# One feed-forward block by groups of tokens, a bias table scaled on another engine, and norms taken one group later, in a four-layer transformer kernel

## The chip, the cores and the metric

The kernel runs on one core of one Trainium2 chip. The metric is the device time of one execution in microseconds (us), lower being better. The core has five engines that run their own instruction streams and meet only through semaphores: TensorE (PE, with its weight loads shown apart as PEld), VectorE (DVE), ScalarE (ACT), GpSimd (POOL) and SyncE (SP, which here only issues DMAs).

## The reference, cut to what matters

The input x is (2, 1024, 128). Four layers follow each other; in each, x = norm(x + attention(x)) and then x = norm(x + feed_forward(x)), all in float32. The parts that the change touches are these:

```python
# layer 0, feed-forward: W_up (128 x 512) and W_down (512 x 128) are dense weights with butterflies folded in
h = gelu(x @ W_up + bias_h)                  # exact gelu
x = layernorm(x + h @ W_down + b_con + down_bias)
# layer 1, attention: 16 heads; a bias that depends on the distance is added to the scores
bias = -p[head] * log(1 + a[head] * |i - j|)
# layer 1, feed-forward: two local-attention layers; the second ends with
h = layernorm(shift_token(x)) @ w1 + b1;  a, g = split(h)
x = layernorm(x0 + x + (a * gelu(g)) @ w2 + b2)
```

## The kernel before

Tokens lie on the 128 partitions in 16 tiles of 128, kept in `x_tok`; four tiles are a group (NG = 4 groups of 512 tokens). `xT` is the transposed copy, channels on partitions, which TensorE needs as an operand.
**The first feed-forward** (`l0_ffn`, `feed_forward`). A small first block turns the down weights with TensorE (L987), turns the bias row with four 1-column matmuls (L991) and has VectorE copy and add them (L998, L1001). The second block loops over the two batch rows with `Fori`. In one turn, TensorE makes the hidden activations of two groups, 8 matmuls of 512 columns (L1034), in a ring of two PSUM banks: matmul n waits for the gelu n-2. ScalarE applies gelu (L1065). TensorE then does the down matmuls of both groups (L1044), and after each group's 16 adds the output bias by four more matmuls of `ones` with a two-row bias (L1048). VectorE does the norm of a group at once (class `Norm`: residual add L228, statistics L240 and L243, variance L245; ScalarE takes the root, L273; VectorE scales, L261, and copies to `x_tok`, L268). TensorE transposes the normed group (L281), and ScalarE stores it to `xT` (L287). The second turn begins when the first is done on each engine.

**The lead block of the first attention of layer 1** (`l1_attention`, the first `nc.Block()`). TensorE projects q and k (L1260) and v (L1263). For each x of 0 to 3 VectorE multiplies by the two rope tables (`lead_vector`, L1272 and L1275: first the product that must cross partitions, whose end is `rotated`, then the other). SP waits for `rotated` and issues four DMAs that move it across partitions (`lead_sync`, L1285); GpSimd waits for them and adds the two products (`lead_pool`, L1298). `lead_vector(x)` waits for GpSimd's add of x-2. After its 16 crossings SP issues the nine loads of the local layers' weights (`f1.load`, L1686 and L1654 to L1661). ScalarE meanwhile makes the bias table of the first pair of heads in 8 pieces of 480 columns: a logarithm (L1312) and a scaling by a per-partition factor (L1319) for each, and at its end copies v (L1289).

**The end of the second local layer** (`local_layer` with `last` true, behind the loop over tiles). For each group g TensorE makes three hidden pieces (`hidden`, L1868, two matmuls of 512 columns each, in two PSUM slots), a transpose of the normed input of the next group (`turn_h`, L1878), and the down matmuls of the group before (`down`, L1889, 24 entries). ScalarE does gelu of each piece (L2163), the bias and scale of the transposed input (`take_h`, L2155), the root of the norm (L439) and the store to `xT` (L2171). VectorE multiplies the gate by the other half (`product`, L2045), adds the result of `down` to x (`add_down`, L2052), and norms: `vector_stats` (L429, L432, L434) and `vector_scale` (L445, L447). `turn_x` (L1904) transposes the normed group. The order is written out by hand in three loops over g, one for each engine.

Of the kernel before, what the change touches and what calls it, by code (L numbers as in the profile page):

```python
# [24 lines left out]
ds = bass.ds  # L25
# [93 lines left out]

class Kernel:  # L120
# [51 lines left out]

class Norm:

    DVE_STEPS = 13

    def __init__(self, k, ctx, name, per):
        self.k = k
        self.y_full = Signal(k.sem(name + "_y_full", ctx), per)
        self.y_free = Signal(k.sem(name + "_y_free", ctx), per)
        self.var_ready = Signal(k.sem(name + "_var_ready", ctx), per)
        self.root_ready = Signal(k.sem(name + "_root_ready", ctx), per)
        self.xn_ready = Signal(k.sem(name + "_xn_ready", ctx), per)
        self.turned = Signal(k.sem(name + "_turned", ctx), per)
        self.xT_ready = Signal(k.sem(name + "_xT_ready", ctx), per)
        self.passed = k.sem(name + "_passed", ctx)  # L190

    def start(self, pe, dve, act):
        if pe is not None:
            self.y_full.start(pe), self.turned.start(pe)
        if dve is not None:
            self.y_free.start(dve), self.var_ready.start(dve), self.xn_ready.start(dve)
        if act is not None:
            self.root_ready.start(act), self.xT_ready.start(act)

    def vector(self, dve, chain, it, e, slot, tile0, y, scale=None, normed=True, also=None, more=None,  # L200
               y_full=None, y_free=None, wait_y=True):

        self.vector_stats(dve, chain, it, e, slot, tile0, y, scale, normed, also, more, y_full, y_free, wait_y)
        self.vector_scale(dve, chain, it, e, slot, tile0, normed)

    def vector_pipelined(self, dve, chain, it, groups):

        for n in range(len(groups) + 1):
            if n < len(groups):  # L210
                args, more = groups[n]
                self.vector_stats(dve, chain, it, *args, **more)
            if n >= 1:
                args, more = groups[n - 1]
                self.vector_scale(dve, chain, it, *args[:3], normed=more.get("normed", True))

    def vector_stats(self, dve, chain, it, e, slot, tile0, y, scale=None, normed=True, also=None, more=None,
                     y_full=None, y_free=None, wait_y=True):

        k, nc = self.k, self.k.nc  # L220
        x = k.x_tok[:, ds(tile0 * C, 512)]
        res = k.res[:, slot, :]
        full, e_full = y_full or (self.y_full, e)
        free, e_free = y_free or (self.y_free, e)
        if wait_y:
            dve.wait_ge(full.sem, full.at(it, e_full))
        if scale is None:
            nc.vector.tensor_tensor(res, x, y, ALU.add).then_inc(free.sem, 1)  # L228
        else:
            nc.vector.scalar_tensor_tensor(res, y, scale, x, ALU.mult, ALU.add).then_inc(free.sem, 1)  # L230
        dve.wait_ge(free.sem, free.at(it, e_free))
        if also is not None:
            chain.step(nc.vector.tensor_tensor(res, res, also, ALU.add))
        if more is not None:
            more(res)
        if not normed:
            chain.step(nc.vector.tensor_scalar(x, res, 1.0, None, ALU.mult))
            return
        for i in range(GROUP):
            chain.done(nc.vector.bn_stats(k.stats[:, slot, i, :], res[:, i * C:(i + 1) * C]))  # L240
        chain.wait_apart(self.passed)
        for i in range(GROUP):
            chain.done(nc.vector.bn_aggr(k.mv[:, slot, i, :], k.stats[:, slot, i, :]))  # L243
        chain.wait()
        nc.vector.tensor_scalar(k.rstd[:, slot, 0, :], k.mv[:, slot, :, 1], EPS, None, ALU.add  # L245
                                ).then_inc(self.var_ready.sem, 1)

    def vector_scale(self, dve, chain, it, e, slot, tile0, normed=True):

        k, nc = self.k, self.k.nc  # L250
        x, res = k.x_tok[:, ds(tile0 * C, 512)], k.res[:, slot, :]
        if not normed:
            dve.wait_ge(self.turned.sem, self.turned.at(it, e - 2))
            nc.vector.tensor_scalar(k.xn[:, slot, :], res, 1.0, None, ALU.mult).then_inc(self.xn_ready.sem, 1)
            dve.wait_ge(self.xn_ready.sem, self.xn_ready.at(it, e))
            return
        dve.wait_ge(self.root_ready.sem, self.root_ready.at(it, e))
        chain.step(nc.vector.reciprocal(k.rstd[:, slot, 2, :], k.rstd[:, slot, 1, :]))
        dve.wait_ge(self.turned.sem, self.turned.at(it, e - 2))
        for i in range(GROUP):  # L260
            ins = nc.vector.tensor_scalar(k.xn[:, slot, i * C:(i + 1) * C], res[:, i * C:(i + 1) * C],  # L261
                                          k.mv[:, slot, i, 0:1], k.rstd[:, slot, 2, i:i + 1],
                                          ALU.subtract, ALU.mult)
            if i < GROUP - 1:
                chain.done(ins)
        ins.then_inc(self.xn_ready.sem, 1)
        dve.wait_ge(self.xn_ready.sem, self.xn_ready.at(it, e))
        chain.step(nc.vector.tensor_scalar(x, k.xn[:, slot, :], 1.0, None, ALU.mult))  # L268

    def scalar_root(self, act, it, e, slot):  # L270
        k = self.k
        act.wait_ge(self.var_ready.sem, self.var_ready.at(it, e))
        k.nc.scalar.activation(k.rstd[:, slot, 1, :], k.rstd[:, slot, 0, :], ACT.Sqrt  # L273
                               ).then_inc(self.root_ready.sem, 1)

    def tensor(self, pe, it, e, slot, bank):
        k = self.k
        pe.wait_ge(self.xn_ready.sem, self.xn_ready.at(it, e))
        pe.wait_ge(self.xT_ready.sem, self.xT_ready.at(it, e - 1))
        for i in range(GROUP):  # L280
            mm = pe.transpose(bank[:, i * P:(i + 1) * P], k.xn[:, slot, i * C:(i + 1) * C], k.ident[:, :])  # L281
        mm.then_inc(self.turned.sem, 1)

    def scalar_store(self, act, it, e, bank, col):
        k = self.k
        act.wait_ge(self.turned.sem, self.turned.at(it, e))
        k.nc.scalar.copy(k.xT[:, ds(col, 512)], bank[:, 0:512]).then_inc(self.xT_ready.sem, 1)  # L287
# [3086 lines left out]
```

## Time and profile before

| what | value |
|---|---|
| median of 3 runs | 2791.44 us (2787.14 to 2791.49) |
| the profiled execution's own time | 2789.14 us |
| its span | 2787.4 us |
| PE busy | 2510.4 us (90%) |
| DVE busy | 1808.1 us (65%) |
| ACT busy | 1544.2 us (55%) |
| POOL busy | 1249.6 us (45%) |
| mean granted clock of TensorE | 0.945 of full |

The profile is one execution. Busy times are sums over instructions; a matmul's end is modelled. [...] The time lies 1.7 us above the span, which begins at the first recorded instruction.

### The profile page before, as it was taken

How to read it: one execution, taken by the hardware profiler on the slowest of the kernel's cores; microseconds unless marked ns; L12 is line 12 of the kernel's file. 1: busy time of each engine (PE TensorE's matmuls, PEld its weight loads, DVE VectorE, ACT ScalarE, POOL GpSimd, SP SyncE). 2: the span in 40 equal slices, each digit the busy share in tenths (PEclk: the TensorE clock that was granted, in tenths of full speed). 3: DMA queues.
4: the chain of work that ended last, by engine and by line, in shares of the span. 5: the costliest groups of instructions: out<-in, count | busy, mean ns of one | idle time of the engine just before them, and what ended most of it. 6: DMA issues, size and time to landing. Idle time of an engine off the chain costs nothing. (4 is left out here: it accounts for less than half of the span.)

```text
span 2787.4 us, 52975 instructions
## 1 busy us (share of the span) xinstructions
PE 2510.4 (90%) x20724; PEld 1505.5 (54%) x20756; DVE 1808.1 (65%) x3331; ACT 1544.2 (55%) x2932; POOL 1249.6 (45%) x1635
## 2 busy tenths in 40 slices
PE   4877699999999999899798769998978999999998
PEld 3554477777777777666466523333532222236776
DVE  8784466776766776678478366665567888853333
ACT  3453466666666665566476446565224767664443
POOL 4572366766766666464154046664162333320000
PEclk6887799999999999999999879999987999999999
DMA  4000200100100100021011030010014000000000
GB/s 149 32 2 1 69 23 23 24 23 22 26 23 19 28 23 16 24 68 40 9 40 32 4 122 34 34 34 6 0 41 138 23 26 26 26 1 1 5 5 8
DMA packets 54012, 87.14 MB, mean 31 GB/s; under 512 B 18076, under 2 KB 23966, under 8 KB 52615
## 3 DMA queue, kind: packets, MB, share of 16 engines
q1 hardware_dynamic: 53768, 83.78, 10.3%
q8 instruction: 166, 2.72, 0.4%
q14 instruction: 78, 0.64, 0.1%
HBM read 46.19 MB, written 7.34 MB: 19 GB/s over the span
## 5 line engine op out<-in xcount | busy, mean ns | idle before, releaser
L1403 POOL TENSOR_TENSOR l_probs<-l_probs,l_row_inv 128x1024 f32<-128x1024 f32 x256 | 481.5, 1901 | 288.1 <-DVE l_row_inv L1514 288.1
L2701 ACT ACTIVATE l_probs_T<-bank 128x512 f32<-128x512 f32 (+3 forms) x896 | 439.5, 555 | 267.1 <-PE bank L2556 264.0
L2626 DVE TENSOR_REDUCE l_lowest<-bank 128x1 f32<-128x1024 f32 (+7 forms) x512 | 486.9, 984 | 154.6 <-PE bank L2538 80.9
L1526 DVE CUSTOM_DVE_ANT_0 l_probs<-bank,l_neg_bias 128x1024 f32<-128x1024 f32 x256 | 303.2, 1222 | 200.0 <-PE bank L1433 199.8
L1597 ACT COPY l_probsT<-bank 128x512 f32<-128x512 f32 x256 | 149.8, 586 | 297.8 <-PE bank L1450 297.8
L1587 ACT ACTIVATE l_probs<-l_probs,l_neg_max 128x1024 f32<-128x1024 f32 x256 | 292.7, 1146 | 13.2 <-DVE l_neg_max L1526 9.7
L2535 PE MATMUL bank<-l_k_rows,l_q_rows 72*128 72x512 bf16 (+2 forms) x896 | 270.3, 374 | 26.6 <-DMA l_q_rows<-l_parts_q 20.5
L2556 PE MATMUL bank<-l_q_rows,l_k_rows 120*128 120x512 bf16 (+3 forms) x896 | 261.1, 360 | 21.5 <-POOL l_q_rows L2461 18.5
L1450 PEld LDWEIGHTS bank<-ident,l_probs 128*128 128x128 f32 x2048 | 219.3, 141 | 102.4 <-POOL l_probs L1403 87.9
L1433 PE MATMUL bank<-l_k,l_q 64*128 64x512 f32 x1024 | 259.4, 626 | 10.3 <-DVEq L48 6.0
L2573 PE MATMUL bank<-l_probs_T,l_v_pair 128*32 128x512 f32 (+3 forms) x1792 | 251.3, 561 | 11.3 <-issue 4.3
L1450 PE MATMUL bank<-ident,l_probs 128*128 128x128 f32 x2048 | 254.9, 278 | 0.6 <-ACT l_probsT L1597 0.6
L1466 PE MATMUL bank<-l_probsT,l_v 128*64 128x128 f32 x4096 | 251.6, 276 | 0.0
L1466 PEld LDWEIGHTS bank<-l_probsT,l_v 128*64 128x64 f32 x4096 | 221.0, 137 | 52.1 <-ACT l_probsT L1597 43.4
L2535 PEld LDWEIGHTS bank<-l_k_rows,l_q_rows 72*128 72x128 bf16 x896 | 70.6, 98 | 265.0 <-DVE l_lowest L2626 113.2
L2461 POOL TENSOR_TENSOR l_q_rows<-l_low_turned,l_tile_rows 24x256 bf16<-24x256 f32 x256 | 156.3, 610 | 125.5 <-DVE l_low_turned L2632 107.0
L3169 ACT ACTIVATE f_hid<-bank,f_b 128x512 f32<-128x512 f32 x144 | 98.1, 687 | 131.0 <-PE bank L3125 130.8
L1538 DVE COPY l_probsT<-bank 128x512 f32<-128x512 f32 x256 | 163.6, 680 | 2.0 <-PE bank L1450 2.0
L2556 PEld LDWEIGHTS bank<-l_q_rows,l_k_rows 120*128 120x128 bf16 x896 | 80.8, 98 | 140.6 <-ACT l_probs_T L2701 53.3
L3137 PEld LDWEIGHTS bank<-f_w,f_hid 128*128 128x128 f32 x1152 | 136.8, 195 | 16.3 <-issue 16.3
L1433 PEld LDWEIGHTS bank<-l_k,l_q 64*128 64x128 f32 x1024 | 89.7, 189 | 97.0 <-issue 86.8
L3137 PE MATMUL bank<-f_w,f_hid 128*128 128x128 f32 x1152 | 137.1, 278 | 0.0
(367 smaller groups left out, 4107.9 us busy)
## 6 DMA issues: line engine op xcount, KB each, us to landing
l_rot_across<-l_rot SPq DMA_DIRECT2D x256, 64.0 KB, 2.0
l_k_rows<-l_parts_k SPq DMA_DIRECT2D x64, 144.0 KB
l_q_rows<-l_parts_q SPq DMA_DIRECT2D x192, 48.0 KB
f1l_v_skewed<-f1l_v SPq DMA_DIRECT2D x64, 130.0 KB, 2.4
f_coef<-in_L_up_weights SPq DMA_DIRECT2D x3, 1536.0 KB, 11.6
f_coef<-in_L_down_weights SPq DMA_DIRECT2D x9, 512.0 KB, 3.8
f_w<-in_L_w SPq DMA_DIRECT2D x2, 2304.0 KB, 16.1
l_parts_q<-l_parts SPq DMA_DIRECT2D x4, 768.0 KB, 4.2
```

The lines of the kernel that those rows point to most:

```text
L1403: nc.gpsimd.tensor_tensor(p, p, rinv[:, u:u + 1].broadcast_to([P, L]), ALU.mult).then_inc(p_full.sem, 1)
L1433: mm = pe.matmul(slots[j][:, i * 512:(i + 1) * 512], q[rows, b, n * P:(n + 1) * P], kr[rows, b, i * 512:(i + 1) * 512], start=True, stop=True)
L1450: mm = pe.transpose(t_bank[2 * j + half][:, c * P:(c + 1) * P], probs[:, n % RING, j, c0:c0 + P], k.ident[:, :])
L1466: mm = pe.matmul(o_bank[j * L1_D:(j + 1) * L1_D, c0:c0 + P], v[:, bv, t, j * L1_D:(j + 1) * L1_D], probsT[:, n % 2, j, t * P:(t + 1) * P], ...
L1526: nc.vector.tensor_tensor_reduce(probs[:, n % RING, j, :], slots[j][:, :], nbias[:, odd, j, c0:c0 + L], 1.0, HUGE, ALU.add, ALU.min, nmax[ ...
L1587: nc.scalar.activation(p, p, ACT.Exp, bias=nmax[:, u:u + 1], scale=-1.0, accum_out=rsum[:, u:u + 1]).then_inc(e_full.sem, 1)
L2535: mm = pe.matmul(slot[:, c0:c1], qs[0:ROWS, i, j, qt * P:(qt + 1) * P], ks[0:ROWS, i, j, c0:c1], start=True, stop=not causal or c1 <= last ...
L2556: pe.matmul(ring[bank][:, c0 - half * 512:512], ks[0:R_ROWS, i, j, kb * P:(kb + 1) * P], qs[0:R_ROWS, i, j, c0:(half + 1) * 512], start=Tr ...
L2573: mm = pe.matmul(acc_bank[32 * g:32 * g + 32, c0 - half * 512:512], vz[:, c, j, kb, :], pT[:, slot_of(p, step_of[j, kb]), c0:(half + 1) * ...
L2626: v_.tensor_reduce(low[:, j, 0, qt:qt + 1], s_slot[place["scores", p, n] % 2][:, 0:seen(qt)], AX.X, ALU.min).then_inc(s_free, 1)
L2701: nc.scalar.activation(pT[:, slot_of(t - 1, n), c0:c1], ring[bank][:, c0 - half * 512:512], ACT.Exp, scale=-1.0).then_inc(e_full, 1)
L3137: mm = pe.matmul(y[:, i * C:(i + 1) * C], hid[:, m % 2, c, i * P:(i + 1) * P], w.w2[:, e, c, :], start=c == 0 and i == 0, stop=c == CH - 1 ...
```

## The change

Three independent parts, and the removal of classes that nothing uses any more (`Norm`, `project_turned`).

1. `l0_ffn` becomes one block over four groups with no loop. The bias row is turned first and the down weights are turned behind the first group's hidden matmuls. The ring for hidden pieces has four banks. TensorE's order is written out. The output bias is added to `x_tok` by GpSimd ahead of the results, and the four bias matmuls of each group go. The norm is the class `TokenNorm` that the other stages use: it works in place on `x_tok` (no copy L268), and VectorE scales group g-1 after the statistics of group g.
2. In the lead block VectorE does the eight scalings of the first bias table, two ahead of each `lead_vector`; ScalarE keeps the logarithms.
3. At the end of the second local layer the statistics of group g-1 move behind the group's three products, the scaling of group g-2 moves behind `add_down(g-1)`, ScalarE's root moves behind its third gelu and its store behind `take_h`, and TensorE's `turn_x` moves behind `turn_h`.

```diff
 def l0_ffn(k, mats):
...
+            c.step(g_.tensor_tensor(bias_y[:, 0, :], bias_y[:, 0, :], bias_y[:, 1, :], ALU.add))
+            for g in range(NG):
+                x = group(g).rearrange("p (t c) -> p t c", c=C)
+                g_.tensor_tensor(x, x, bias_y[:, 0:1, :].broadcast_to([P, GROUP, C]), ALU.add).then_inc(based, 1)
...
+            def rise(g):
+                for c in range(CH):
+                    n = CH * g + c
+                    need(pe, h_ready, n - 3)
+                    pe.matmul(bank(n), up[:, 1, c * P:(c + 1) * P], k.xT[:, xcol(g):xcol(g) + 512], start=True, stop=True
+                              ).then_inc(h_full, 1)
...
+            def fall(g):
+                need(pe, y_added, g - 1)
+                pe.wait_ge(down_ready, 1)
+                for c in range(CH):
+                    pe.wait_ge(h_ready, CH * g + c + 1)
+                    for i in range(GROUP):
+                        mm = pe.matmul(...)
+                mm.then_inc(y_full, 1)
...
+            mm.then_inc(bias_turned, 1)
+            rise(0)
+            for c in range(CH):
+                mm = pe.transpose(k.ps_turned[0][:, c * P:(c + 1) * P], down[:, 1, c * P:(c + 1) * P], k.ident[:, :])
+            mm.then_inc(down_turned, 1)
+            rise(1)
+            fall(0)
+            rise(2)
+            fall(1)
+            pe.wait_ge(bias_ready, 1)
+            norm.tensor(pe, 0)
+            rise(3)
+            fall(2)
+            norm.tensor(pe, 1)
+            fall(3)
+            norm.tensor(pe, 2)
+            norm.tensor(pe, 3)
...
         @block.scalar
+            act.wait_ge(bias_ready, 1)
+            for g in range(NG):
+                for c in range(CH):
...                  # gelu of piece CH * g + c
+                if g >= 2:
+                    norm.scalar_root(act, g - 2)
+                if g == 3:
+                    norm.scalar_store(act, 0)
+            norm.scalar_root(act, 2)
+            norm.scalar_store(act, 1)
+            norm.scalar_root(act, 3)
+            norm.scalar_store(act, 2)
+            norm.scalar_store(act, 3)
...
         @block.vector
+            for g in range(NG):
+                dve.wait_ge(y_full, g + 1)
+                dve.wait_ge(based, g + 1)
+                v_.tensor_tensor(group(g), group(g), k.ps_out[g % 2][:, :], ALU.add).then_inc(y_added, 1)
+                dve.wait_ge(y_added, g + 1)
+                norm.vector_stats(own, g)
+                if g >= 1:
+                    norm.vector_scale(dve, own, g - 1)
+            norm.vector_scale(dve, own, NG - 1)
```

```diff
+                        def first_table(n):
+                            dve.wait_ge(logs.sem, logs.at(0, n))
+                            c0 = (n // 2) * PIECE
+                            nc.vector.tensor_scalar(nbias[:, 0, n % 2, c0:c0 + PIECE], logs_[:, n % 2, :],
+                                                    cols[:, 2 + n % 2:3 + n % 2], None, ALU.mult
+                                                    ).then_inc(bias_ready.sem, 1)
                         for x in range(4):
+                            first_table(2 * x)
+                            first_table(2 * x + 1)
                             dve.wait_ge(first_full, x + 1)
                             lead_vector(dve, 0, 0, x, slots[x % 2], first_free)
...
-                        for n in range(PIECES + 1):
-                            if n < PIECES:
-                                logarithm(act, 0, n)
-                            if n >= 1:
-                                table(act, 0, 0, n - 1)
+                        for n in range(PIECES):
+                            logarithm(act, 0, n)
```

```diff
 # TensorE, g = 1 to 3
                 hidden(g, 0)
-                if last and g >= 2:
-                    turn_x(g - 2)
                 down(g - 1)
                 hidden(g, 1)
                 if g + 1 < NG:
                     turn_h(g + 1)
+                if last and g >= 2:
+                    turn_x(g - 2)
                 hidden(g, 2)
 # VectorE
                 product(F1_CHUNKS * g)
                 if g == 1:
                     stats_of(NG - 1)
+                add_down(g - 1)
                 if last and g >= 2:
                     norm.vector_scale(dve, c, g - 2)
-                add_down(g - 1)          # held the statistics of g - 1 too
                 product(F1_CHUNKS * g + 1)
                 product(F1_CHUNKS * g + 2)
+                if last:
+                    last_stats(g - 1)
...
-            if last:
-                norm.vector_scale(dve, c, NG - 2)
             add_down(NG - 1)
             if last:
+                last_stats(NG - 1)
+                norm.vector_scale(dve, c, NG - 2)
                 norm.vector_scale(dve, c, NG - 1)
 # ScalarE
                 gelu(F1_CHUNKS * g)
-                if last and g >= 2:
-                    store(g - 2)
                 gelu(F1_CHUNKS * g + 1)
                 if g == 1:
                     rstd_of(NG - 1)
+                if g + 1 < NG:
+                    take_h(g + 1)
+                if last and g >= 2:
+                    store(g - 2)
+                gelu(F1_CHUNKS * g + 2)
                 if last:
                     norm.scalar_root(act, g - 1)
-                if g + 1 < NG:
-                    take_h(g + 1)
-                gelu(F1_CHUNKS * g + 2)
```

## Rows read from the trace of the kernel before

**Rows 1.** Windows of the three stages: length, busy per engine (instructions), PEclk, DMA, GB/s.
```profile
239.40:294.40 55.00, 45.01 (x220) 30.43 (x220) 16.18 (x66) 19.09 (x28) 0.00 (x0) 0.81 0.00 1
294.40:313.60 19.20, 10.93 (x24) 5.73 (x24) 5.16 (x8) 12.59 (x19) 5.68 (x10) 0.59 0.41 117
1556.60:1608.10 51.50, 31.66 (x121) 21.28 (x119) 21.94 (x81) 21.44 (x29) 5.00 (x4) 0.80 0.00 1
```
**Rows 2.** Timeline of PE, first feed-forward: start, length, engine, line, instruction, idle before.
```profile
240.49 1.86 PE L991 MATMUL bank<-ones,f_up_bias_row 1*128 1x1 f32 x8
244.11 10.24 PE L1034 MATMUL bank<-xT,f_up 128*128 x16 [1.75 <-ACTq L48]
254.18 3.73 PE L1044 MATMUL bank<-f_w_down,f_hid 128*128 128x128 f32 x32
257.85 1.15 PE L1048 MATMUL bank<-f_bias_y,ones 2*128 2x128 f32 x8
268.08 1.11 PE L281 MATMUL bank<-ident,x_new 128*128 128x128 f32 x4 [3.64 <-DVE x_new L261]
```
**Rows 3.** Windows: the granted clock around idle stretches, columns as in rows 1.
```profile
264.50:268.00 3.50, 0.00 (x0) 0.00 (x0) 2.89 (x15) 0.69 (x2) 0.00 (x0) 0.80 0.01 2
273.00:274.00 1.00, 1.00 (x3) 0.38 (x2) 0.00 (x0) 0.37 (x2) 0.00 (x0) 0.80 0.00 0
1585.00:1587.00 2.00, 2.00 (x10) 2.00 (x11) 0.00 (x0) 0.58 (x1) 0.00 (x0) 0.50 0.03 8
```
**Rows 4.** Timeline of the last norm in the local layer: VectorE, then ScalarE's last store.
```profile
1602.42 0.69 DVE L2052 TENSOR_TENSOR x_tok<-x_tok,bank 128x512 f32<-128x512 f32 x1 [3.37 <-PE bank L1889]
...
1605.12 1.11 DVE L447 TENSOR_SCALAR x_tok<-x_tok,f1l1n_mean_var,f1l1n_rstd 128x128 f32<-128x128 f32 x4
...
1607.46 0.58 ACT L2171 COPY xT<-bank 128x512 f32<-128x512 f32 x1 [2.11 <-PE bank L1904]
```
**Rows 5.** Timeline of the lead block: VectorE, SP's queue, GpSimd.
```profile
296.63 1.29 DVE L1272 SCALAR_TENSOR_TENSOR l_rot<-bank,l_rope 128x512 f32<-128x512 f32 x2 [3.81 <-PE bank L1260]
...
297.35 11.18 SPq L1285 DMA_DIRECT2D l_rot_across<-l_rot  x16
...
304.01 1.27 POOL L1298 TENSOR_TENSOR l_q<-l_rot,l_rot_across 128x512 f32<-128x512 f32 x1 [1.26 <-DMA l_rot_across<-l_rot]
...
312.62 0.45 SPq L1661 DMA_DIRECT2D f1w_b<-in_L_ffn_b  x1
```
**Rows 6.** VectorE's scaling of 1024 columns (by form: sum, mean ns), ScalarE's logarithms (timeline).
```profile
L1139 DVE TENSOR_SCALAR l_rope<-l_turns,l_freq 128x1024 f32<-128x1024 f32 x1 | 0.7, 749 | 0.0
...
296.03 1.28 ACT L1312 ACTIVATE l_logs<-l_dist,l_bias_cols 128x480 f32<-128x480 f32 x2
```
**Rows 7.** Timeline: a VectorE instruction on 4 columns beside one of GpSimd.
```profile
1561.86 0.51 DVE L434 TENSOR_SCALAR f1l1n_rstd<-f1l1n_mean_var 128x4 f32<-128x4 f32 x1
...
1561.09 1.26 POOL L1825 TENSOR_TENSOR x_tok<-x_tok,f1w_b 128x512 f32<-128x512 f32 x1
```
**Rows 8.** Timeline of PE, end of the second local layer.
```profile
1551.52 2.94 PE L1889 MATMUL bank<-f1w_w,f1l_hid 128*128 128x128 f32 x24
...
1563.99 3.47 PE L1868 MATMUL bank<-x_new,f1w_w 128*128 128x512 f32 x4 [5.66 <-ACT x_new L2155]
...
1580.07 1.95 PE L1868 MATMUL bank<-x_new,f1w_w 128*128 128x512 f32 x4 [0.90 <-ACT x_new L2155]
...
1585.75 5.33 PE L1889 MATMUL bank<-f1w_w,f1l_hid 128*128 128x128 f32 x24
```
**Rows 9.** Timeline of ScalarE and of one product of VectorE there.
```profile
1561.68 1.28 ACT L439 ACT_TABLE_LOAD   x1
...
1563.09 0.76 ACT L2155 ACTIVATE x_new<-bank,f1w_cols 128x512 f32<-128x512 f32 x1
...
1577.06 0.69 ACT L2163 ACTIVATE residual<-bank,f1w_cols 128x512 f32<-128x512 f32 x1 [5.08 <-PE bank L1868]
...
1568.22 0.75 DVE L2045 SCALAR_TENSOR_TENSOR f1l_hid<-bank,f1w_cols,residual 128x512 f32<-128x512 f32 x1 [0.58 <-ACT residual L2163]
```

More of the change, by code:

```diff
@@ L169, in xcol @@
     return (g // 2) * XB + PAD + (g % 2) * 512
[L174 to L212, printed above, removed]
-            if n >= 1:
[L214 to L287, printed above, removed]
@@ new lines, in l0_ffn, with _ @@
+        h_full, h_ready, y_full, y_added, based, own_s, own_pool = (sem(n) for n in (
+            "h_full", "h_ready", "y_full", "y_added", "x_and_bias", "own_dve", "own_pool"))
+        norm = TokenNorm(k, ctx, "f0n")
+        block = ctx.enter_context(nc.Block())
+        group = lambda g: k.x_tok[:, g * 512:(g + 1) * 512]
+        bank = lambda n: k.ps_all[:, (n % 4) * 512:(n % 4 + 1) * 512]
+        @block.sync
+        def _(sp):
+            sp.dma_start(up_bias[:, :], d["L0_up_bias"]).then_inc(loaded, 16)
+            for i in range(2):
+                sp.dma_start(bias_y[:, i, :], d["L0_y_bias"][i, :].partition_broadcast(P)).then_inc(loaded, 16)
@@ new lines, in _ @@
+            for g in range(NG):
+                for c in range(CH):
+                    n = CH * g + c
+                    act.wait_ge(h_full, n + 1)
+                    if c == 0:
+                        need(act, y_full, g - 1)
+                    nc.scalar.activation(hid[:, g % 2, c, :], bank(n), ACT.Gelu, bias=bias_h[:, c:c + 1]
+                                         ).then_inc(h_ready, 1)
+                if g >= 2:
+                    norm.scalar_root(act, g - 2)
+                if g == 3:
+                    norm.scalar_store(act, 0)
@@ L1072, in _ @@
+            norm.scalar_root(act, 2)
[3 more added lines that the diff above has]
+            norm.scalar_store(act, 3)
+            act.wait_ge(norm.xT_ready, NG)
         @block.vector
         def _(dve):
-            norm.start(None, dve, None)
-            own.start(dve)
-            with dve.Fori(0, B) as b:
-                chain = Chain(dve, own, b)
-                for g in range(HALVES):
-                    norm.vector(dve, chain, b, g, g, b * TPB + g * GROUP, k.ps_out[g][:, :])
-                chain.close()
+            v_ = nc.vector
@@ new lines, in _ @@
+            own = Count(dve, own_s)
+            dve.wait_ge(loaded, 48)
+            dve.wait_ge(bias_turned, 1)
+            v_.tensor_tensor(bias_h[:, :], k.ps_turned[1][:, 0:CH], up_bias[:, :], ALU.add).then_inc(bias_ready, 1)
+            dve.wait_ge(down_turned, 1)
+            v_.tensor_copy(w_down[:, :, :], k.ps_turned[0][:, :].rearrange("p (c e) -> p c e", e=C)).then_inc(down_ready, 1)
+            for g in range(NG):
[6 more added lines that the diff above has]
+                    norm.vector_scale(dve, own, g - 1)
```

165 lines of the change are left out of this document (24 added, 141 removed).

## The prediction

> **What bounds the kernel now.** I read the busy table first: TensorE is busy for 90% of the span, so there is little slack in the long stages, and none of them is touched. The page's chain covers only the last layer. 
>
> **Part 1, the first feed-forward.** Removed: four sets of bias matmuls, 4 x 1.15 = 4.6 us [rows 2]; the seam between blocks (TensorE ends the bias turn at 242.35 and starts hidden matmuls at 244.11, 1.75 us); the second pass's start. Added: nothing on TensorE. GpSimd's adds (four of 512 columns at about 1.27, by the one like it in [rows 5]) follow loads issued at the block's start and end by about 248, 6 us before the first result: no cost; even 4 us later they would be hidden.
>
> Now in order. The bias turn takes 1.86 us from 239.4, to 241.3. [...] With the clock back about 246 they end at 247.1, the turn of the down weights (1.11 at half clock, [rows 2]; about 0.6 at full) at 247.8, rise(1) at 251.2, fall(0) (16 matmuls in 32 entries, 3.73 us, [rows 2]) at 255.0, rise(2) at 258.4, fall(1) at 262.1. The gelus (0.69 each, [rows 9]) keep pace in four banks.
>
> Next in TensorE's queue stands the transpose of group 0. It waits for scale(0), and VectorE does that only behind add and statistics of group 1, which wait for fall(1). From add to the end of a scale is 1602.42 to 1606.23, 3.8 us [rows 4]; the root is ready here, so 3.6, plus 0.2 of hand-over: TensorE stands 3.8 us, with rise(3) queued behind the wait. The same wait comes behind fall(2) (transpose 1, fall(3) queued behind it) and behind fall(3). So: 265.9; transposes 0.7; rise(3) with two of four matmuls at half clock 5.1, 271.7; fall(2) 275.5; stall, 279.3; transposes and fall(3), the first 3.4 to 4.4 us of these at half clock, 285.7 to 286.8; chain 3.8; scale(3) 1.35; transposes at half clock 1.1; store and hand-over 0.75. End 292.7 to 293.8 against 294.3: the saving is 1.5 to 0.5, and I take **-1.0**. The 4.6 us of matmuls are eaten by stalls that the old order did not have in this number (two inside instead of one, and a longer tail). Bounds: -5 if the clock stays up through all three stalls (then rise(3), fall(3) and the last transposes save 4 more), +6 if it stays down from 262 on (rise(3) 3.4 and fall(2), fall(3) 3.7 each, less what is counted).
>
> **Part 2, the lead block.** ScalarE loses eight scalings of about 0.6, but it does not end this block. SP does: 16 crossings end at 297.35 + 11.18 = 308.53, nine weight loads follow, the last ends at 312.62 + 0.45 = 313.07, and the next block starts at 313.6 [rows 1, 5]. SP's crossings start with the first product at 297.3, half of the 1.29 us pair that starts at 296.63 [rows 5]. VectorE now does two tables first: logarithms end at 296.7 and 297.3 [rows 6]; a scaling of 1024 columns takes 0.749 us, so one of 480 about 0.42, and lead_vector(0) starts at 297.8 instead of 296.63: +1.2 us, carried through SP's issues (8 x 0.63, so that x=1 is bound by the queue), GpSimd's add (304.01, now 305.2, [rows 5]) and lead_vector(3), on to SP's end. Then tables 6 and 7 stand in front of lead_vector(3), beginning at 305.25, as GpSimd begins its add. A 4-column instruction of VectorE took 0.51 us, and ended at 1562.37, with GpSimd's add, at 1562.35 [rows 7]: such a scaling waits for GpSimd's running add. So they start at 306.45, and the third delay is about 0.8. I take **+1.9**. Bounds: 0 (if the pieces fit in VectorE's idle time ahead of lead_vector(0), 3.81 us, which needs earlier logarithms; no row has that) and +3.5 (eight scalings at 0.7, all in line, two collisions).
>
> [...]
>
> **Part 3, the end of the second local layer.** Before, turn_x(g-2) stood ahead of down(g-1), and scale(g-2) behind a root that itself waited on ScalarE for a table load. TensorE stands 51.5 - 31.7 = 19.8 us of this stage [rows 1], 5.66 of them ahead of 1563.99 [rows 8], most of the rest at the three turns of x and ahead of down(3), and its clock falls in them (downs of 5.33 against 2.94).
> New order, first group: ScalarE goes from its exponential (1561.67) to take_h(2) without the table load of 1561.68 and the root (1.4 us, [rows 9]): hidden(2,0) starts at 1562.5 instead of 1563.99. gelu(5) ends at 1564.4, its product at 1565.2, down(1) runs 1565.2 to 1569.2 (partly at half clock), hidden(2,1) to 1571.0, turn_h(3) 1571.6, turn_x(0) (scale(0) is done at 1571.8) 1572.4, hidden(2,2) 1574.3, hidden(3,0) 1576.1. Before, hidden(3,0) ran from 1580.07 to 1582.02 [rows 8]: 5.9 us won so far. down(2) ends at 1579.1, hidden(3,1) 1581.0. gelu(9) is held up by root(1) and two table loads (1.28 each) to 1579.0, so product(9), add_down(2) and scale(1) end at 1582.5, and turn_x(1) waits 1.5: 1583.1; hidden(3,2) 1585.0; gelu and product (0.69 and 0.75, [rows 9]) let down(3) start at 1586.8: ends 1589.7 at full clock. Before it ended just ahead of the add at 1602.42 [rows 4]. Then the tail grows: statistics of group 3, scale(2), scale(3): chain 3.8, turn_x(2), store(2), turn_x(3), store(3) of 1.1, 0.6, 1.1, 0.6 and hand-overs: 1597.2 against 1608.1. That is -10.9; one stretch at half clock more than I have drawn costs about 1 to 2, so I take **-10**. Bounds: -12 (clock up at once after 1562.5, no wait at turn_x(1)) and +3.5 (below).
>
> Table loads: the row's load takes 1.28 us and the root and take_h follow at 1563.09 [rows 9], nothing between. [...]
>
> **Sum.** -1.0 + 1.9 - 10 = **-9.1 us**. On the profiled execution's own 2789.14 that is 2780.0; the median of the runs is 2.3 higher, so I predict 2791.44 - 9.1 = **2782.3 us**.
>
> **Rivals.**
> A. *The tail gives only half.* gelu(9) and root(1) turn into the bound of both remaining groups: each gelu of a new group waits for statistics (1.4 us), root (0.2) and two loads (2.6), 4.2 us behind the last product. Against it: down(g-1) and hidden (4.8 us) lie beside these 4.2. If down starts late, about 2.5 us for each of two groups is lost: sum -4, 2787.4. Chance 0.17.
> B. *The clock stays up in part 1, or its stalls are shorter*: part 1 gives 5 instead of 1, sum -13, 2778.4. For it: in the pause of 3.64 us the clock held for the first 2.1 [rows 2, 3]. Against it: each pause here is 3.8. Chance 0.12.
> C. [...] Chance 0.06.
> D. *The change does nothing measurable in part 3* because its pauses are the DMA wait of the last group (5.66 us, which stays): it stays, but it is 5.7 of the 19.8. Chance 0.03, sum +0.9, 2792.3.
>
> **How the numbers follow.** The forecast holds 0.62, with its own range of -6 to -12. What can be told from no change is 0.2%, 5.6 us. Faster by more: nearly all of the forecast, B, and a fifth of A, 0.76; within: the rest of A, D and half of C, 0.19; slower: half of C, and the forecast's share with part 1 near its bound of +6, 0.05. The range that leaves 2 in 10 out reaches to A below the forecast's gain and to B above it: 2777.3 to 2788.3.
>
> **What would show it.** Part 1: three pauses of 3.6 to 4 us on TensorE ahead of transposes, no instruction of a bias line, the stage 0 to 2.5 us shorter. Part 2: SP's first crossing 1.2 later, SP's last issue about 1.9 later, VectorE's seventh scaling stretched by GpSimd's add. Part 3: TensorE without a pause over 2 us from down(1) to down(3), 24 down entries in about 3 us, stage shorter by 10. If the lead block is not longer, part 2 was wrong; if the feed-forward's clock is 1.00 in the pauses, part 1 was.

## The result, and the profile after

The changed kernel takes 2781.2 us (median of 6 runs, 2777.9 to 2787.8); the kernel before takes 2791.6 (6 runs, 2787.1 to 2794.1). The ratio is 0.9966, with a 95% interval of 0.9951 to 0.998: 6 to 14 us faster, 10.4 by the medians. 2782.3 was predicted, from 9.1 us less.

The profiled execution of after took 2784.16 us, only 5.0 less than that of before. So the stages have to be read one by one. First the busy times of after, from its page (share of the span, instructions):

```profile
PE 2514.1 (90%) x20724; PEld 1505.2 (54%) x20724; DVE 1809.0 (65%) x3335; ACT 1538.6 (55%) x2923; POOL 1254.9 (45%) x1640
```

They say almost nothing: TensorE is 3.7 us busier by the sum, though matmuls were taken away, because in this execution the same matmuls of unchanged code took 13.6 us more (6.3 ahead of the first feed-forward, 4.3 and 3.0 in the fourth and fifth rows of the table below). Next the windows of the feed-forward, the lead block and the tail of after (length, busy of PE, PEld, DVE, ACT, POOL, clock, DMA share, GB/s), which answer [rows 1]:

```profile
241.10:293.90 52.80, 40.78 (x189) 29.13 (x189) 14.08 (x62) 19.07 (x28) 5.38 (x5) 0.79 0.01 3
293.90:314.60 20.70, 11.12 (x24) 4.88 (x24) 9.15 (x16) 7.58 (x11) 5.66 (x10) 0.58 0.39 109
1561.95:1601.10 39.15, 26.36 (x121) 15.93 (x119) 20.95 (x81) 20.27 (x28) 5.01 (x4) 0.89 0.00 1
```

The last one holds the same 121 TensorE instructions as the window of 51.50 us of before. Of the 12.35 us that it is shorter, 5.3 are busy time of TensorE (31.66 to 26.36, the clock being 0.89 instead of 0.80) and 7.05 are its idle time (19.84 to 12.79).

Between the same two instructions of each trace, the difference of the two profiled executions comes apart like this:

| stretch | before | after | difference |
|---|---|---|---|
| start to the first feed-forward (unchanged code) | 239.5 | 241.2 | +1.7 |
| first feed-forward (part 1) | 55.5 | 53.1 | -2.4 |
| lead block, from GpSimd's column copies to the next ones (part 2) | 18.7 | 20.3 | +1.6 |
| attention of layer 1 and first local layer (unchanged) | 1067.7 | 1069.8 | +2.1 |
| second local layer up to its first take_h (unchanged) | 158.2 | 160.5 | +2.3 |
| its tail, first take_h to last store (part 3) | 68.5 | 56.2 | -12.3 |
| last store to the third layer's first matmul (unchanged) | 2.9 | 4.7 | +1.8 |
| rest (unchanged) | 1176.5 | 1176.7 | +0.2 |

The three parts give -13.1 together, unchanged code takes 8.1 back. Of these, 6.3 lie in stretches where nothing but the clock was seen to differ. Over the twelve profiled kernels, all with the same code in it, the stretch of the first row lasts between 238.6 and 241.4 us, and that of the fourth between 1067.7 and 1071.1, on the whole the longer the lower its granted clock (0.987 in the shortest, 0.981 in the three longest); differences of this size come without any change of the code. For the fifth row that is less sure: it lasts 157.3 to 158.2 us in the four kernels without the whole of part 3, but 159.8 to 160.5 in six of the eight that have it (157.3 and 157.8 in the other two). Whether part 3 takes something back there stays open; the median of part 3 alone, 12.2 us below the kernel before, shows nothing of it. The 1.8 us in front of the third layer is another matter (below).

In the first row the clock has to be read from the matmuls. Up to 75 us the clock column of after says 1.00, where that of before goes down to 0.50, and yet the same two matmuls take longer in after (before, then after):

```profile
31.03 0.43 PE L747 MATMUL bank<-l_wv,xT 128*64 128x128 f32 x2
...
30.96 0.69 PE L576 MATMUL bank<-l_wv,xT 128*64 128x128 f32 x2
```

So that column is no reading of the clock there, and the means over the whole span (0.951 after, 0.945 before) can't be compared.

TensorE in the feed-forward of after, with the pauses in brackets, answers [rows 2]:

```profile
241.21 1.83 PE L849 MATMUL bank<-ones,f_up_bias_row 1*128 1x1 f32 x8 [1.10 <-PEq L474]
242.98 6.17 PE L833 MATMUL bank<-xT,f_up 128*128 128x512 f32 x8
...
256.43 3.60 PE L833 MATMUL bank<-xT,f_up 128*128 128x512 f32 x8
259.87 3.73 PE L843 MATMUL bank<-f_w_down,f_hid 128*128 128x128 f32 x32
267.23 0.63 PE L286 MATMUL bank<-ident,x_tok 128*128 128x128 f32 x4 [3.63 <-DVE x_tok L276]
267.69 5.29 PE L833 MATMUL bank<-xT,f_up 128*128 128x512 f32 x8
272.82 3.73 PE L843 MATMUL bank<-f_w_down,f_hid 128*128 128x128 f32 x32
280.09 1.11 PE L286 MATMUL bank<-ident,x_tok 128*128 128x128 f32 x4 [3.54 <-DVE x_tok L276]
281.00 5.90 PE L843 MATMUL bank<-f_w_down,f_hid 128*128 128x128 f32 x32
290.44 2.36 PE L286 MATMUL bank<-ident,x_tok 128*128 128x128 f32 x8 [3.53 <-DVE x_tok L276]
```

No matmul of the output bias is left (L849 only turns the bias row of the hidden layer), and there are three pauses of 3.5 to 3.6 us, each released by VectorE's scale of a group (L276) ahead of a transpose. The matmuls behind a pause are slow: rise(3) takes 5.29 us where rise(2) took 3.60, fall(3) 5.90 where fall(2) took 3.73. The clock in two of these pauses and behind the first (columns as above):

```profile
263.60:267.20 3.60, 0.00 (x1) 0.00 (x1) 3.31 (x15) 1.28 (x1) 0.00 (x0) 1.00 0.00 0
267.20:272.80 5.60, 5.57 (x12) 2.58 (x13) 0.00 (x0) 2.01 (x3) 0.00 (x0) 0.70 0.01 1
276.50:280.00 3.50, 0.06 (x1) 0.00 (x0) 3.27 (x15) 0.20 (x1) 0.00 (x0) 0.82 0.00 0
```

VectorE is busy for 3.3 us of each pause: it is the chain of add, statistics and scale. The clock held at 1.00 through the whole first pause and fell behind it (0.74 in the us from 268, 0.50 from 269 to 271, back at 1.00 from 272); in the second it fell inside (0.82), and stood at 0.50 from 280 to 285.

The lead block of after (VectorE, SP's queue, GpSimd), to be laid beside [rows 5]:

```profile
296.01 1.05 DVE L1186 TENSOR_SCALAR l_neg_bias<-l_logs,l_bias_cols 128x480 f32<-128x480 f32 x2 [4.39 <-ACT l_logs L1141]
296.98 1.28 DVE L1101 SCALAR_TENSOR_TENSOR l_rot<-bank,l_rope 128x512 f32<-128x512 f32 x2
...
304.59 1.63 DVE L1186 TENSOR_SCALAR l_neg_bias<-l_logs,l_bias_cols 128x480 f32<-128x480 f32 x2
306.14 1.27 DVE L1104 TENSOR_TENSOR l_rot<-bank,l_rope 128x512 f32<-128x512 f32 x2
...
297.69 11.56 SPq L1114 DMA_DIRECT2D l_rot_across<-l_rot  x16
...
313.56 0.46 SPq L1493 DMA_DIRECT2D f1w_b<-in_L_ffn_b  x1
...
304.31 1.26 POOL L1127 TENSOR_TENSOR l_q<-l_rot,l_rot_across 128x512 f32<-128x512 f32 x1 [1.27 <-DMA l_rot_across<-l_rot]
```

The first crossing is issued 3.4 us behind GpSimd's column copies (294.30) instead of 2.4, the last load ends 19.7 behind them instead of 18.1. A pair of scalings takes 0.85 us elsewhere in this block (the first pair 1.05, since it waits for a logarithm); the pair at 304.59 takes 1.63. Its first half alone, the seventh scaling, takes 1.25 us instead of 0.47:

```profile
304.59 1.25 DVE L1186 TENSOR_SCALAR l_neg_bias<-l_logs,l_bias_cols 128x480 f32<-128x480 f32 x1
```

It starts 0.28 us behind the start of GpSimd's add and ends at 305.84, 0.27 us behind its end (305.57), while the add takes its usual 1.26.

TensorE in the tail of after, answering [rows 8]:

```profile
1567.81 2.64 PE L1700 MATMUL bank<-x_new,f1w_w 128*128 128x512 f32 x4 [4.13 <-ACT x_new L1991]
1570.50 3.82 PE L1721 MATMUL bank<-f1w_w,f1l_hid 128*128 128x128 f32 x24
...
1576.85 0.63 PE L1736 MATMUL bank<-ident,x_tok 128*128 128x128 f32 x4 [0.37 <-DVE x_tok L276]
1577.31 3.60 PE L1700 MATMUL bank<-x_new,f1w_w 128*85 128x512 f32 x8
1580.74 2.94 PE L1721 MATMUL bank<-f1w_w,f1l_hid 128*128 128x128 f32 x24
...
1587.05 0.63 PE L1736 MATMUL bank<-ident,x_tok 128*128 128x128 f32 x4 [1.64 <-issue]
...
1590.95 2.94 PE L1721 MATMUL bank<-f1w_w,f1l_hid 128*128 128x128 f32 x24 [1.55 <-DVE f1l_hid L1877]
1597.48 1.08 PE L1736 MATMUL bank<-ident,x_tok 128*128 128x128 f32 x4 [3.58 <-issue]
```

From down(1) to the end of down(3) no pause is longer than 1.64 us, the clock is 1.00 from 1576 to 1594, and the second and third down take 2.94 where one of before took 5.33.

The third layer's first matmul, before and then after, with what it waited for:

```profile
1610.90 8.53 PE L2508 MATMUL bank<-xT,l_w 128*128 128x512 f32 x14 [3.48 <-DMA l_w<-in_L_qkv]
...
1605.70 8.35 PE L2344 MATMUL bank<-xT,l_w 128*128 128x512 f32 x14 [5.29 <-DMA l_w<-in_L_qkv]
```

### The profile page after: what moved, and what is told of

It reads as the page before. It is cut to its first block and busy times, and to the rows that moved or that the text cites. A ratio compares the mean times of both kernels' runs of the same rounds, so it can differ in the third digit from the quotient of the medians.

```text
span 2782.4 us, 52841 instructions
## 1 busy us (share of the span) xinstructions
PE 2514.1 (90%) x20724; PEld 1505.2 (54%) x20724; DVE 1809.0 (65%) x3335; ACT 1538.6 (55%) x2923; POOL 1254.9 (45%) x1640
## 3 DMA queue, kind: packets, MB, share of 16 engines
q1 hardware_dynamic: 54052, 83.91, 10.4%
## 5 line engine op out<-in xcount | busy, mean ns | idle before, releaser
L1424 ACT ACTIVATE l_probs<-l_probs,l_neg_max 128x1024 f32<-128x1024 f32 x256 | 292.6, 1146 | 13.1 <-DVE l_neg_max L1363 9.5
L2392 PE MATMUL bank<-l_q_rows,l_k_rows 120*128 120x512 bf16 (+3 forms) x896 | 261.0, 360 | 21.6 <-POOL l_q_rows L2297 18.7
L1270 PE MATMUL bank<-l_k,l_q 64*128 64x512 f32 x1024 | 259.4, 626 | 10.4 <-DVEq L48 6.0
```

What stands on the lines that cost most here:

```text
L1270: mm = pe.matmul(slots[j][:, i * 512:(i + 1) * 512], q[rows, b, n * P:(n + 1) * P], kr[rows, b, i * 512:(i + 1) * 512], start=True, stop=True)
L1424: nc.scalar.activation(p, p, ACT.Exp, bias=nmax[:, u:u + 1], scale=-1.0, accum_out=rsum[:, u:u + 1]).then_inc(e_full.sem, 1)
L2392: pe.matmul(ring[bank][:, c0 - half * 512:512], ks[0:R_ROWS, i, j, kb * P:(kb + 1) * P], qs[0:R_ROWS, i, j, c0:(half + 1) * 512], start=Tr ...
```

## The experiments

Ten kernels. Stage lengths come from their profiles, between the instructions of the table above; times are medians, beside runs of the kernel before on the same chip.

**Part 1 alone.** The kernel before with the new `l0_ffn`.

> Only part 1 (the first feed-forward in one block), the rest as before. Theory T (each part's gain or cost sits in its own stage, and the three add up): this stage lasts 52.7 us instead of 55.1, with three pauses of about 3.6 us on TensorE ahead of transposes of normed groups; the time is 1 to 3 us lower, within what can be told from none. Rival R (most of the 10 us between the medians comes from stretches of unchanged code in which the TensorE clock happened to lie otherwise): the stage is 2.4 us shorter all the same, but the median moves by -5 to +5 with no relation to it.

Measured: 2788.0 us against 2791.1, ratio 0.9989 (0.998 to 0.9998). The stage lasts 53.0 us (before 55.5), with three pauses ahead of transposes of 10.7 us in sum. As theory T says, at its upper edge (3.1 us less where 1 to 3 were expected); the interval reaches from 0.6 to 5.6 us.

**Part 2 alone.** The kernel before with `first_table` on VectorE.

> Only part 2 (VectorE scales the first bias table), the rest as before. T: the lead block is 1.6 us longer (GpSimd's column copies to the next ones 20.3 us instead of 18.7), with the first crossing's issue about 1 us later and the scalings 7 and 8 stretched to 1.6 us for the pair by GpSimd's add; the time is 1 to 2 us higher. Rival: ScalarE was the bound after all, then the block is not longer and the time lower.

Measured: 2795.5 against 2791.1, ratio 1.0014 (1.0005 to 1.0023): slower by 1.4 to 6.4 us. The block lasts 20.3 us, the first crossing comes 3.4 us behind the column copies, and one pair of scalings takes 1.63. This answers who bounds the block: it is not ScalarE. The stage is as theory T says, the time (4.4 us more where 1 to 2 were expected) is not. The median is 2.8 above what the stage shows; in its profile the unchanged stretch behind the block is 3.0 longer than in that of before, and 1.6 lies within the interval. What the 2.8 are stays open.

**Part 3 alone.** The kernel before with the new orders at the end of `local_layer`.

> Only part 3 (norms of the second local layer one group later), the rest as before. T: from the third hidden piece of group 0 to the last store 47.7 us instead of 60.0, and the time 10 to 12 us lower, so that this part alone does as well as the whole change. R: the stage is shorter by 12, but the median by 5 or less, as the later stages give it back.

Measured: 2778.9 against 2791.1, ratio 0.9951 (0.9937 to 0.9965). The tail lasts 56.2 us, to a hundredth as in the whole change, instead of 68.5. Rival R falls: what the stage wins arrives at the end. The three parts alone give -3.1, +4.4 and -12.2, in sum -10.9, where the whole gives -10.4.

**Part 3 without its deferral.** Of the part, only what can move while statistics and root stay. Against the kernel with the whole part 3:

```diff
 # add_down(g), VectorE
+                if last:
+                    last_stats(g)
...
-                if last:
-                    last_stats(g - 1)     # behind the third product
 # ScalarE
+                if last:
+                    norm.scalar_root(act, g - 1)
                 gelu(F1_CHUNKS * g + 2)
-                if last:
-                    norm.scalar_root(act, g - 1)
```

> Part 3 without its deferral of statistics and root: turn_x, scale and store stand late as in the change, take_h ahead of the root, but VectorE takes the statistics right behind add_down and ScalarE the root ahead of its third gelu, as before. T1 (both halves matter, the statistics of 1.4 us and two table loads ahead of a group's last products hold down() up): the stage is 5 to 8 us shorter than before, 4 to 6 longer than with the whole part. Rival T2 (all of it comes from turn_x no longer standing ahead of down and hidden): 11 to 12 us shorter, as with the whole part.

Measured: 2784.7 against 2791.1, ratio 0.9976 (0.9966 to 0.9986), the tail 64.1 us: 4.5 shorter than before by the profile, 6.4 less time, where the whole part gives 12.3 and 12.2. T2 falls. T1 has the mechanism right, since both halves matter, but not the sizes: the order alone gives less than its 5 to 8 us, and keeping statistics and root late is worth 7.9 us, more than its 4 to 6. Statistics and root were not moved apart, so how the 7.9 divides between them is not shown. ScalarE and TensorE of this kernel at the last group show why:

```profile
1586.56 1.28 ACT L439 ACT_TABLE_LOAD   x1
1587.85 0.20 ACT L439 ACTIVATE f1l1n_rstd<-f1l1n_rstd 128x4 f32<-128x4 f32 x1
1588.07 1.28 ACT L2166 ACT_TABLE_LOAD   x1
1589.37 0.68 ACT L2166 ACTIVATE residual<-bank,f1w_cols 85x512 f32<-85x512 f32 x1
1590.07 1.28 ACT L439 ACT_TABLE_LOAD   x1
```

```profile
1585.75 1.88 PE L1868 MATMUL bank<-x_new,f1w_w 128*85 128x512 f32 x4
1590.89 5.49 PE L1889 MATMUL bank<-f1w_w,f1l_hid 128*128 128x128 f32 x24 [3.25 <-DVE f1l_hid L2045]
```

The third gelu of the group (1589.37) stands behind the root with a table load on either side of it; down(3) waits for its product for 3.25 us instead of 1.55, and then runs at a clock of 0.50 for 5.49 us instead of 2.94. Here 1.7 us more of a wait came with 2.55 us more of matmuls, 4.2 in sum.

**Scalings behind the products.** In the lead block of the changed kernel, `first_table(2x)` and `(2x + 1)` follow `lead_vector(x)` instead of standing ahead of it.

> The changed kernel, but in the lead block VectorE scales tables 2x and 2x+1 behind lead_vector(x) instead of ahead of it. Theory T (part 2 costs time only because the scalings stand ahead of the products that SP's crossings wait for, and tables 6 and 7 behind GpSimd's add): the block is back at 18.7 to 19 us (GpSimd's column copies to the next ones) from 20.3, the first crossing is issued about 1 us earlier, time 2777 to 2780. Rival T': VectorE's load itself is what costs (the scalings hold up whatever comes later), then the block stays at 20 us or more.

Measured: 2780.7 us against 2791.3, ratio 0.9958 (0.9944 to 0.9972); the block is 19.5 us, and the first crossing is again issued 2.4 us behind the column copies. Half confirmed: the 1.0 us ahead of the first product is gone, 0.8 of the block's 1.6 is back (19.5 where 18.7 to 19 were expected), and one pair still takes 1.61 us beside GpSimd's add and stands ahead of the last `lead_vector`. The remaining 0.8 can't be put down to that pair alone: with the old order, and no scaling on VectorE, the block lasts 18.7, 18.8, 18.8, 19.3 and 19.7 us in five kernels, and with it goes how long SP's 16 crossings take to issue (11.1 to 11.2 us in the three short ones, 11.7 and 12.1 in the other two; 11.5 here). The time cannot be told from that of the changed kernel.

**The pauses filled.** What is computed does not change; the added matmuls' results are not used.

```diff
...              # def fill(bank_): four matmuls of ident by ones, 512 columns each
+            fill(k.ps_turned[1][:, :])
             norm.tensor(pe, 0)
             rise(3)
             fall(2)
+            fill(k.ps_turned[1][:, :])
             norm.tensor(pe, 1)
             fall(3)
+            fill(bank(0))
             norm.tensor(pe, 2)
```

> The changed kernel, with four extra 512-column matmuls (identity by ones, results unused) in each of TensorE's three pauses in the first feed-forward. Theory K (of the cost of the pauses, the wait itself is one half and the fallen clock the other): the granted clock stays at 1.00, rise(3) takes 3.6 us instead of 5.3, fall(3) 3.7 instead of 5.9, the transposes 0.6 instead of 1.1; the stage is 3 to 5 us shorter, 48 to 50 instead of 52.7. Rival W (only the wait counts): the same length within 0.5 us.

Measured: 2775.0 against 2791.3, ratio 0.9941 (0.9926 to 0.9956). The stage is 48.3 us instead of 53.1. The waits are as long as before, but TensorE and its clock in them, and the matmuls behind them, look like this:

```profile
262.11 3.60 PE L865 MATMUL bank<-ones,ident 128*128 128x512 f32 x8
265.81 0.66 PE L286 MATMUL bank<-ident,x_tok 128*128 128x128 f32 x4
266.30 3.60 PE L833 MATMUL bank<-xT,f_up 128*128 128x512 f32 x8
...
277.50 3.74 PE L843 MATMUL bank<-f_w_down,f_hid 128*128 128x128 f32 x32
```

```profile
262.00:266.00 4.00, 3.90 (x13) 1.64 (x12) 3.31 (x15) 1.28 (x1) 0.00 (x0) 1.00 0.00 0
273.00:277.00 4.00, 3.90 (x13) 1.64 (x11) 3.31 (x15) 0.21 (x1) 0.00 (x0) 1.00 0.00 0
```

Rise(3) takes 3.60 instead of 5.29, fall(3) 3.74 instead of 5.90, and the clock is 1.00 from 262 to 287. Theory K holds and rival W falls: three pauses of 10.7 us in sum cost 4.8 more by the clock, and work without use, put into them, gave it back. (The clock's share is thus a third of what the pauses cost, not one half.)

**Matmuls in the pauses.** The same stage with useful work there.

```diff
             fall(1)
             pe.wait_ge(bias_ready, 1)
-            norm.tensor(pe, 0)
             rise(3)
             fall(2)
-            norm.tensor(pe, 1)
+            norm.tensor(pe, 0)
             fall(3)
+            norm.tensor(pe, 1)
             norm.tensor(pe, 2)
             norm.tensor(pe, 3)
```

> The changed kernel with TensorE's order in the first feed-forward as fall(1), rise(3), fall(2), transpose of group 0, fall(3), transposes of 1, 2 and 3, so that matmuls lie in the pauses. T (the pauses eat what part 1 removed): two of three pauses go and with them the fallen clock, the stage lasts 41.5 to 44 us instead of 52.7, time 2769 to 2773. Rival: the wait moves to another step (VectorE's norms or ScalarE's table loads), then 47 us or more.

Measured: 2768.4 against 2791.3, ratio 0.9912 (0.9896 to 0.9927), the stage 40.8 us. TensorE's timeline of it:

```profile
263.51 3.60 PE L833 MATMUL bank<-xT,f_up 128*128 128x512 f32 x8
266.94 3.73 PE L843 MATMUL bank<-f_w_down,f_hid 128*128 128x128 f32 x32
270.51 0.60 PE L286 MATMUL bank<-ident,x_tok 128*128 128x128 f32 x4
270.95 3.74 PE L843 MATMUL bank<-f_w_down,f_hid 128*128 128x128 f32 x32
274.52 0.60 PE L286 MATMUL bank<-ident,x_tok 128*128 128x128 f32 x4
278.22 0.66 PE L286 MATMUL bank<-ident,x_tok 128*128 128x128 f32 x4 [3.10 <-DVE x_tok L276]
```

One pause is left. The rival, that the wait moves elsewhere, falls. Stage and time are both a little below what was expected (41.5 to 44 and 2769 to 2773). Moving two calls gives 12.3 us in this stage, as much as the whole of part 3, and five times part 1.

**All of it.** The last order; scalings behind the products; VectorE's scale of group 2 ahead of the last add, with ScalarE's store of group 2 ahead of its last root; and `f1.load(sp)` moved from the end of the lead block's SP list to the start of the next block's.

> The last two together (tables behind lead_vector, TensorE's order in the feed-forward), and two more: VectorE scales group 2 ahead of the last group's add, with the last stores in that order, and the nine weight loads leave the lead block's SP queue for the start of the next block's. Expected: feed-forward 40 to 43 us, lead block 17 us (GpSimd's last add then ends it, at 16.5 to 17.5 from the column copies), time 2765 to 2771. If the loads disturb the crossings of the next block, the gain there (about 2 us) is missing.

Measured: 2763.8 (2762.5 to 2766.4) against 2791.3, ratio 0.9897 (0.9881 to 0.9912), the fastest by its median. Feed-forward 40.7 us (the early scale gives nothing that can be seen: 40.8 without it), lead block 17.2. The gain there is not given back by the moved loads: the stretch behind the block lasts 1068.5 us with and without them.

**The whole change without part 2.** `first_table` goes, ScalarE scales again.

> The changed kernel without part 2: ScalarE scales the first bias table again. Theory T (part 2 costs what its stage shows, 1.1 to 1.6 us): lead block 18.7 to 19.7 us, time 2778.5 to 2780.5, against 2781.2 for the whole change. Rival P (part 2 costs more than its stage shows, as its median alone, 4.4 us over that of the kernel before, says): 2775.5 to 2777.5. Also told: whether the load of the third layer's weights still lands 3.9 to 4.1 us after its issue, as in the whole change, or 2.3, as in each part alone.

Measured: 2777.6 against 2790.6, ratio 0.9952 (0.9938 to 0.9966), lead block 18.8 us. The median is 3.7 below that of the whole change, with ranges that overlap (2773.6 to 2781.2 here), and it lies on the border between theory T and rival P, so it settles neither. In this pair of profiles the block is 1.5 us shorter. That part 2 costs time is shown by the kernel with part 2 alone, whose interval (1.4 to 6.4 us) leaves out no change; this one agrees in direction, but its interval overlaps that of the whole change. The load in front of the third layer lands 3.9 us after its issue, late as in the whole change.

**All of it, tables on ScalarE.** The fastest version with the old place of the scalings.

> The fastest version so far (matmuls in the feed-forward's pauses, weight loads at the next block's start), but with the first bias table on ScalarE as before the change. The lead block ends with GpSimd's last add, and VectorE's products ahead of it are no longer held up by scalings that wait for GpSimd: block 16.3 to 16.8 us instead of 17.2, time 2762 to 2763.5 instead of 2763.8. Rival: ScalarE, with 16 activations of 0.6 us and the copies of v behind them, becomes the bound, then 17.2 or more.

Measured: 2768.2 (2759.6 to 2769.3) against 2790.6, ratio 0.9909 (0.9894 to 0.9923). The block is 16.8 us instead of 17.2, so the step of the expectation on the block is right and the rival (ScalarE as the bound) falls, but the time is not lower: 0.4 us in a stage cannot be seen in medians that lie 4 apart with ranges that overlap.

## Why the prediction was right, and where its terms were off

**The time.** 2782.3 against 2781.2. The forecast's mechanism held in all three parts, but the terms were not all of the right size, and one was missing. That the time came out within 1.1 us is partly luck: the three stages gave 4.0 us more than the sum of the forecast (-13.1 against -9.1), and 2.7 us of it did not arrive in the medians.

**Part 1: -1.0 predicted, -2.4 measured** (at the edge of the 0 to 2.5 named as its test). The steps are there: no bias matmuls, three pauses, each behind add and statistics of the next group, matmuls at half clock behind them (5.33 us at 0.50 where 2.94 at 1.00 is the pair of [rows 8]). In the pause of before that begins at 264.4, windows of half a us have the clock at 1.00 up to 266.5, 2.1 us into it, at 0.50 from 267.0 to 273.0, and at 1.00 again from 273.5. The steps up to rise(1), four hidden matmuls in 5.8 us with the clock back about 246 and then four in 3.4, were my estimates; in after rise(0) takes 6.17 us, the clock is 0.50 up to 248.0 (246.2 with the start moved by 1.8 us) and 1.00 from there, and rise(2) takes 3.60 at 1.00. The chain takes 3.5 to 3.6 us where I took 3.8, which over three pauses is 0.7 us, half of the difference. Laid beside the forecast with the start moved by 1.8 us, fall(1) ends 0.3 earlier and rise(3) with the transposes ahead of it takes 5.6 instead of 5.8; what is left is tenths. The clock is no part of the gain: rise(3) lost 1.7 us (5.29 instead of 3.60), as I had, and fall(3) with its transposes took 6.8, inside my 6.4 to 7.5. One sign that I had named speaks against me: a clock of 1.00 in the pauses was to mean that part 1 was wrong, and in the first pause it was 1.00. The loss came all the same, because the clock fell behind that pause; the sign was ill chosen. The bound of -5, with the clock up through all stalls, is borne out by the filled pauses, where the stage gave another 4.8. What I did not see in the profile of before is how cheap the cure is: rise(3) and fall(2) needed nothing from the transpose that stood ahead of them.

**Part 2: +1.9 predicted, +1.6 measured** in the profiles (the four kernels that carry it as it is: 20.2 to 20.3; those with the old order 18.7 to 19.7, so +0.5 to +1.6). The first crossing is late by 1.0 (1.2 predicted), and the collision is where it was placed: the seventh scaling waits for GpSimd's add of q, and the pair takes 0.8 more. But it delays the last `lead_vector` by 0.45 us only, not by the 0.8 that I had: `lead_vector(3)` waits for that same add anyway, and starts 0.57 behind its end where before it started 0.12 behind. The scaling came second, took 1.25 us instead of 0.47 and ended behind the add; the add came first and kept its 1.26.

**Part 3: -10 predicted, -12.3 measured.** The order worked out gave -10.9, and I took 1 off for a stretch at half clock that did not come. The rest: with 5.35 us taken off for the later start, hidden(2,0) begins at 1562.46 (predicted 1562.5), gelu(9), the first piece of group 3, starts at 1578.3 instead of 1579.0, turn_x(1) ends at 1582.3 instead of 1583.1, and down(3) starts at 1585.6 instead of 1586.8. Rival A named a mechanism that is there and did not decide: gelu(9) does stand behind root(1) and two loads, and costs 1.64 us at turn_x(1), where 1.5 was counted. With statistics and root in their old places it costs 7.9 us more, as the order-only kernel shows. Rival C (half clock all through the tail) did not happen: after down(1) every down took 2.94, at a clock of 1.00 from 1576 to 1594. Its +3.5, the upper bound of this part, was my estimate, and no run shows such a tail.

In the order-only kernel a table load at 1586.56 lasts 1.28 us, begins 0.02 us behind the end of the instruction ahead of it, and the root starts at 1587.85, 0.01 behind its end. So this switch took the 1.28 us of its load and nothing beside it, ahead of the load or behind it, as the steps of the forecast count it.

**The missing term.** The third layer's first weight load lands 4.1 us after its issue in the whole change, 2.3 in the kernel before, and TensorE waits for it: +1.8 us. Part 3 alone has 2.3, part 1 alone 2.4; the change without part 2, and both fast versions, have 3.9 to 4.0. Of the twelve profiles seven have one fetch of instructions among the packets of that stretch; in six of these the load is late, in the seventh (part 1 alone) it is on time, and so it is in the five without a fetch. So the fetch is a suspect, not a cause; it stays open. The 1.8 us, and the variation of unchanged code (3.4 us over twelve profiles), are large enough to account for the 2.7 us between the -13.1 of the stages and the -10.4 of the medians; that they are what lies between them is not shown.

## What to carry to other kernels

Ask of each wait in an engine's hand-written order what is queued behind it and does not need it: two transposes that wait for norms, each put one stage of matmuls later, gave 12 us where the whole of part 1, with 16 matmuls less, gave 2.4. A long pause of TensorE can cost more than itself: behind the first two of 3.5 to 3.6 us here the next matmuls lost 1.7 and 2.2 us, while behind those of 1.6 us in the tail of after they ran at full clock (1.00 from 1587 to 1594). So price a pause with the rows that follow one of its length. And before taking work off an engine, see that this engine ends the block: here SP's issues did, fed by VectorE's products, and the work that ScalarE was relieved of delayed those products.

## What the runs showed of the hardware beyond what was expected

- Matmuls whose results nobody uses, put into pauses of 3.5 us, made a stage 4.8 us shorter (53.1 to 48.3): the pauses stayed as long, and the matmuls and transposes behind them ran at full clock (1.00 from 262 to 287), rise(3) in 3.60 us and fall(3) in 3.74.
- The clock held through a whole pause of 3.6 us and fell only behind it (1.00 from 263.6 to 267.2, then 0.70 over 5.6 us of work); in the next two pauses it fell inside (0.82 and 0.79).
- The same code of some 1070 us lasted between 1067.7 and 1071.1 us in twelve profiled executions of different kernels; in the two that were compared closely (before and after) the clock was what differed, for example 0.79 over 10 us of after's first local tail where before had 1.00.
- A load of 192 KB lands 2.3 to 2.4 us after its issue in six kernels and 3.9 to 4.2 in six; whether that is fixed for a kernel's code, one profile of each can't tell.
